# Normalising the heads' output on ScalarE, tile by tile, in a fused attention and mixture-of-experts kernel

## The diff under test

The multiplication by the reciprocals leaves VectorE's list. ScalarE does it with four activations for each chunk, one for each query tile, whose per-partition scale is that tile's reciprocal; they stand in the same step, behind the exponential of unit n+1 and ahead of the high parts that ScalarE writes in that step. The reciprocals stay on VectorE.

```diff
@@ ScalarE
+            def normalise(n, a):
+                h, c, q = closes(n)
+                act.wait_ge(sums_ready, a + (q + 1))
+                for j in range(TPC):
+                    ins = nc.scalar.activation(heads_out[:, c * TPC + j, h * HD:(h + 1) * HD], acc_of(c)[:, j, 0:HD], ACT.Copy,
+                                               scale=recip[:, q % 2, j:j + 1])
+                ins.then_inc(normed, 1)
+
             def steps_of(p, rows, first, end):
-                u, k = base(act, p, UB), base(act, p, BODY_N)
+                u, a, k = base(act, p, UB), base(act, p, ACCS), base(act, p, BODY_N)
...
+                    if closes(n - LAG - 1, end):
+                        normalise(n - LAG - 1, a)
                     for item in row:
                         if item.work[0] in SPLIT:
                             do_work(k, item, p, u)
@@ VectorE
-            def normalise(n, a):
-                h, c, q = closes(n)
-                dve.wait_ge(sums_ready, a + (q + 1))
-                dst = heads_out[:, c * TPC:(c + 1) * TPC, h * HD:(h + 1) * HD]
-                r = recip[:, q % 2, :].rearrange("p (t o) -> p t o", o=1).broadcast_to([P, TPC, HD])
-                nc.vector.tensor_tensor(dst, acc_of(c)[:, :, 0:HD], r, ALU.mult).then_inc(normed, 1)
...
-                    if closes(n - LAG - 1, end):
-                        normalise(n - LAG - 1, a)
```

More of the change, by code:

```diff
@@ L1040, in sums @@
                 nc.vector.reciprocal(recip[:, q % 2, :], acc_of(c)[:, :, HD]).then_inc(sums_ready, 1)
-            def normalise(n, a):
-                h, c, q = closes(n)
-                dve.wait_ge(sums_ready, a + (q + 1))
-                dst = heads_out[:, c * TPC:(c + 1) * TPC, h * HD:(h + 1) * HD]
-                r = recip[:, q % 2, :].rearrange("p (t o) -> p t o", o=1).broadcast_to([P, TPC, HD])
-                nc.vector.tensor_tensor(dst, acc_of(c)[:, :, 0:HD], r, ALU.mult).then_inc(normed, 1)
             def steps_of(p, rows, first, end):
-                u, a, k, s = base(dve, p, UB), base(dve, p, ACCS), base(dve, p, BODY_N), base(dve, p, BODY_S)
+                u, k, s = base(dve, p, UB), base(dve, p, BODY_N), base(dve, p, BODY_S)
                 whole = [base(dve, p, n) for n in BODY_BANK]
```

## The computation

```python
latent_kv = x @ w_kv_down
kv = latent_kv @ w_kv_up
k, v = (kv[..., :HD], kv[..., HD:])
q = (x @ w_q).reshape(Bx, Tx, N_HEAD, HEAD_SIZE)
scale = HEAD_SIZE ** (-0.5)
att = jnp.einsum('bqhd,bkhd->bhqk', q, k) * scale
att = jnp.where(causal, att, -jnp.inf)
att = jax.nn.softmax(att, axis=-1)
y = jnp.einsum('bhqk,bkhd->bqhd', att, v)
y = y.reshape(Bx, Tx, HD)
return y @ w_out
```

## The kernel as it stood

| | |
|---|---|
| time, median of 3 runs | 843.67 us (841.74 to 844.8) |
| the profiled execution, its own time | 846.13 us |
| its span | 843.6 us |
| busy in the span: TensorE, VectorE, ScalarE, GpSimd | 792.8, 668.6, 469.1, 535.1 us |
| busy from 60 to 690 us (630 us, attention): TensorE, VectorE, ScalarE, GpSimd | 613.13, 528.10, 387.96, 461.25 us |
| granted TensorE clock from 60 to 690 us | 1.00 |
| L1047, the multiplication: times, median | 64, 424 ns |
| L1040, the reciprocals: times, median | 64, 176 ns |
| ScalarE's exponentials waiting for TensorE's scores | 238.8 us, 432 times |
| TensorE's transposes of neg_max (L533) waiting for VectorE | 13.2 us, 15 times |
| TensorE and its weight loads for maxima (L526) waiting for VectorE's maxima | 1.7 and 10.0 us |

### One profiled run, no edit

One profiled execution on the slowest core, in us unless ns is written; L12 is line 12 of the kernel. 1 busy time (PEld: TensorE's weight loads), 2 busy tenths in 40 slices (PEclk: granted clock), 3 DMA queues, 4 the chain that ended last, 5 costly groups with the idle time before them and its releaser, 6 DMA issues. The chain is left out here.

```text
span 843.6 us, 27470 instructions
## 1 busy us (share of the span) xinstructions
PE 792.8 (94%) x11069; PEld 499.9 (59%) x11069; DVE 668.6 (79%) x1679; ACT 469.1 (56%) x814; POOL 535.1 (63%) x536
## 2 busy tenths in 40 slices
PE   6799999999999999999999999999999999789994
PEld 2255666566656665656565656656665674467773
DVE  4988888888888888888888888888888732756678
ACT  4346665656666566556655666565665671334442
POOL 5738595768576867686777767676869690113331
PEclk9679999999999999999999999999999999969998
DMA  4620404040404130422033122402143000000001
GB/s 138 136 51 2 90 2 99 2 89 5 96 2 90 23 77 2 89 47 54 19 72 71 30 41 50 87 14 57 34 90 102 27 3 1 1 1 2 0 1 50
DMA packets 18775, 38.91 MB, mean 46 GB/s; under 512 B 2704, under 2 KB 10288, under 8 KB 18544
## 3 DMA queue, kind: packets, MB, share of 16 engines
q1 hardware_dynamic: 16608, 35.68, 19.0%
q10 hardware_dynamic: 2064, 1.70, 0.6%
HBM read 5.53 MB, written 1.05 MB: 8 GB/s over the span
## 5 line engine op out<-in xcount | busy, mean ns | idle before, releaser
L1271 POOL TENSOR_TENSOR prob_lo<-prob 128x512 f16<-128x512 f32 (+1 forms) x480 | 474.1, 1009 | 182.1 <-ACT prob L836 179.1
L836 ACT ACTIVATE prob<-bank 128x512 f32<-128x512 f32 (+1 forms) x576 | 328.2, 573 | 255.3 <-PE bank L576 238.8
L1007 DVE TENSOR_REDUCE part_max<-bank 128x1 f32<-128x512 f32 x384 | 238.4, 683 | 42.8 <-PE bank L526 41.1
L573 PE MATMUL bank<-ops 128*128 128x512 f16 (+3 forms) x640 | 223.0, 348 | 1.8 <-DMA ops<-max_rows 1.0
L576 PE MATMUL bank<-ops 96*128 96x512 f16 (+3 forms) x640 | 221.6, 351 | 0.0
L592 PEld LDWEIGHTS bank<-v_ext,prob 128*128 128x128 bf16 x2176 | 166.2, 99 | 83.2 <-issue 38.6
L592 PE MATMUL bank<-v_ext,prob 128*128 128x65 f16 x2176 | 213.6, 194 | 1.3 <-ACT prob L836 0.7
L593 PE MATMUL bank<-v_ext,prob 128*128 128x64 f16 x2176 | 212.2, 195 | 0.0
L593 PEld LDWEIGHTS bank<-v_ext,prob 128*128 128x128 bf16 x2176 | 157.2, 98 | 33.5 <-issue 0.3
L603 PE MATMUL bank<-v_ext,prob_lo 128*128 128x65 f16 x2176 | 159.8, 194 | 0.9 <-POOL prob_lo L1271 0.8
L1004 DVE CUSTOM_DVE_ANT_0 bank<-bank,mask_qk 128x128 f32<-128x128 f32 (+3 forms) x256 | 117.8, 523 | 11.4 <-PE bank L526 10.4
(11 more groups left out here) (156 smaller groups left out, 1188.5 us busy)
## 6 DMA issues: line engine op xcount, KB each, us to landing
ops<-pair_qk SPq DMA_DIRECT2D x62, 256.0 KB, 5.1
ops<-pair_qk SPq DMA_DIRECT2D x15, 512.0 KB, 4.6
w2T<-pair_qk SPq DMA_DIRECT2D x8, 256.0 KB, 5.6
w1T<-pair_qk SPq DMA_DIRECT2D x7, 256.0 KB, 5.9
w_cur<-w_all ACTq DMA_DIRECT2D x7, 192.0 KB, 2.3
x_sb<-in_L_attn_x_dram SPq DMA_DIRECT2D x4, 256.0 KB, 4.8
oT<-in_L_attn_w_kv_up_dram SPq DMA_DIRECT2D x1, 1024.0 KB, 8.6
ops<-pair_qk SPq DMA_DIRECT2D x8, 128.0 KB, 2.9
```

Of the source, the lines that this page charges most:

```text
L573: nc.tensor.matmul(part, ops[h][:, KA, keys], ops[h][:, QA, qs], start=True, stop=False)
L836: nc.scalar.activation(prob[:, n % RING, 0:width], score_bank[n % 2][:, 0:width], ACT.Exp).then_inc(exps, 1)
L1007: ins = nc.vector.tensor_reduce(part_max[:, t, g:g + 1], src[:, 0:n], AX.X, ALU.max)
L1271: nc.gpsimd.tensor_tensor(prob_lo[:, n % RING, 0:width], src, hi_of(src), ALU.subtract).then_inc(lo_pool, 1)
```

## Expected

The prediction took TensorE, busy 613 of 630 us in the attention stage, to set the pace. Boundary slips of 6.8 us plus 0.5 us for the last chunk, less 1 us given back, made +6.3 us: 850 us, range 844 to 857.

## Measured

Slower: a run takes 1.1% more time than it did.

The changed kernel takes 853.07 us (median of 4 runs, 848.81 to 855.01) against 843.54 us before (4 runs): a ratio of 1.0112, 95% interval 1.0075 to 1.0148. It is slower, by 9.5 us. The changed kernel's profiled execution took 851.34 us, with a span of 849.6 us.

The account below looks back on a forecast made before the run.

Parts of the forecast that it names:

- the sum: Attention stage: fifteen boundaries cost 6.8 us, the last chunk 0.5 us, 1 us is given back: +6.3 us.
- ScalarE's term: ScalarE's normalisation: 64 columns take about 224 ns, so four activations take 0.9 us, against 0.42 us on VectorE.
- The boundary's slip of 0.45 us, 15 times: Head boundaries: transposes or next chunk's first product slip about 0.45 us, the exponential 0.36 us; fifteen cost 6.8 us.
- Elsewhere harmless: Mid-head, where chunks 0, 1 and 2 close: two score banks and 0.2 to 0.9 us idle time absorb ScalarE's stand.
- VectorE gives 1 us back: VectorE's queue: the removed 0.42 us instruction, 64 times, almost never gates TensorE; 1 us back in total.
- the opposite result: Slip made good in next steps, work banks released sooner: some 4 us less, 840 us; faster by over 0.3%: 0.10.

## Afterwards

### Why the prediction was right

The forecast was 850 us, 844 to 857, slower; the kernel took 853.07 us, 9.5 us more than before. The cause was named rightly, but one term of the sum was missing: the forecast loss was 6.3 us.

- **The main cause.** At the end of each head, where one chunk's accumulator has to be normalised before TensorE can transpose the heads' output or open the next chunk but one, four ScalarE activations of 64 columns take 0.93 us where one VectorE instruction took 0.42 us, and TensorE, 97% busy, stands idle for it: 0.58 us at most boundaries, 10.7 us over the 16 heads, against 0.8 us before. With this chunk alone given back to VectorE the kernel took 842.06 us, against 845.22 us before on that chip; with this chunk alone on ScalarE it took 858.67 us. ScalarE as such isn't needed for it: with the division left on VectorE, and two spare VectorE instructions that hold up this chunk alone, TensorE stood idle 0.48 us and the kernel took 855.76 us.
- **ScalarE's term, "four activations take 0.9 us".** Worked out from 597 ns for 512 columns and 384 ns for 256, and right as a sum: 0.93 us. That was luck, as two errors cancel: one activation takes 318 ns, not 224, but the next starts about 0.2 us behind its start and they overlap. By the Trainium skill, "ScalarE: Activation LUTs", section "Rules for kernel authors", an activation whose bias is a pointer operand costs about 0.3 us and 0.83 ns for each element; an estimate from this is 0.35 us for 64 columns. The trace agrees on the slope (213 ns for 256 columns) and nearly on the single activation (318 ns).
- **The boundary's slip of 0.45 us, 15 times.** This was the delay of TensorE's transposes or first product behind a head's end. Measured: the scores behind a boundary come 0.51 to 0.55 us later. The term was slightly too small, since the four activations start 0.04 us behind the reciprocal, where the sum had none, and take 0.93 us, not 0.90. TensorE starts 0.14 us behind the release, as it did behind VectorE's (0.15 us). The exponential behind the four starts 0.28 us later, not 0.36 us.
- **Elsewhere harmless.** It was said that the exponentials' idle time and two score banks absorb ScalarE's stand in the middle of a head. Shown: with the 48 chunks in the middle on ScalarE and the 16 at boundaries on VectorE nothing is lost. ScalarE's 29.8 us of waiting for reciprocals cost nothing either: with one activation in place of the four 29.0 us of it remained and the kernel took 840.00 us.
- **VectorE gives 1 us back.** It gives back more: of the 81.92 us of a pair, 0.23 us go when only the chunk at the boundary is back on VectorE, and 0.40 us when one ScalarE activation does each chunk. Over 7 pairs that is 1.6 to 2.8 us. At one place of each pair TensorE had waited 0.29 us for a work bank whose reading by VectorE stood behind the multiplication; that wait is gone. The sum looked at VectorE's position at the head's end alone. The sooner release of work banks stood in the prediction only as the way to the opposite result, at 4 us and with the boundary's slip made good in the steps behind it; the slip was not made good: of the 0.51 us behind a pair's boundary VectorE's relief took back 0.08 us, and of the 0.60 us of the other head 0.28 us.
- **The sum.** At full clock the terms come out at 7 x 0.74 + 1.0 = 6.2 us (a pair's added time, and what the last two waits add), where 6.3 was forecast. That closeness is luck too: the boundary's term was too small and so was the relief's, and the two errors cancel.
- **The term that was missing: TensorE's clock.** The prediction counted each wait at its own length. In the profiled execution three of the head boundaries were followed by 3.41 us at 1.2 GHz each, 1.60 us of loss apiece, 4.8 us in all, beside the 6.2 us at full clock. Such stretches come where TensorE first waits 1.24 us for neg_max and, after 1.06 us of work, 0.48 to 0.66 us for the normalisation: at 9 of the 21 such places in the profiles of the three kernels that have both waits (the changed one, the one with only this chunk on ScalarE, the one with the spare VectorE instructions), and at none of the 21 in the three that have only the first (before; this chunk given back to VectorE; one activation). Where the first wait is 0.55 us, at the boundaries inside a pair, none of the 21 places of the former three kernels has one. Whether a place with 1.24 us gets one varied within a kernel: in the changed one, with the same two waits at all seven, three got one. So the lengths of the waits alone don't decide it, and what does is left open. The mean granted clock of all executions agrees: 0.963 to 0.969 after the change and 0.961 to 0.972 with the other two kernels that have both waits, 0.968 to 0.974 before and 0.970 to 0.974 with the other two that have only the first. The Trainium skill, "TensorE: Matmul & The Clock Gate", section "What's actually happening", names the two levels, 1.2 and 2.4 GHz, and that the gate follows how busy the engine has lately been; the trace agrees, with 0.62 us for a score of 512 columns at the lower and 0.38 us at the higher, and with stretches at 9 of 21 places that have the second wait and at none of 21 without it.

### What to carry to other kernels

On a pipeline whose first engine is 97% busy, moving work off an engine that is 84% busy gains only what that engine's queue held up; look for the one place in the period where somebody waits for the moved work, and compare the time from its input to its release, not the busy time. Several small ScalarE instructions in place of one wide one lengthen exactly this. And where a TensorE wait of over a microsecond already stands, a second wait of half a microsecond soon behind it can cost 1.6 us more than itself, through the clock; here it did at 9 of 21 places.

### What the runs showed of the hardware that was not expected

- Two waits of TensorE, 1.24 us and then 0.48 to 0.66 us, with 1.06 us of work between them, were followed by a granted clock of one half for 3.41 us at 9 of 21 places; the first alone at none of 21. The loss was 1.58 to 1.60 us each.
- Four ScalarE activations of 128x64 from a bank of accumulators take 306 to 335 ns each and 0.93 us together; one of 128x256, with a constant factor in place of a factor for each partition, takes 381 ns. The wide one is cheaper by 0.55 us.
